# Product with V in a decoder layer: all full-row matmuls of a unit before all half-row ones

### What does this kernel compute?

```python
q = (query @ Wq).reshape(nb, q_len, H, D).transpose(0, 2, 1, 3)   # nb 16, q_len 64, H 32, D 128
v = (value @ Wv).reshape(nb, q_len, KVH, D).transpose(0, 2, 1, 3) # KVH 8, each repeated 4 times
...
scores = jnp.where(mask == 0, jnp.float32(-1000000000.0), scores)
attn = jax.nn.softmax(scores, axis=-1)
x = jnp.einsum('bhqk,bhkd->bhqd', attn, v)
x = x.transpose(0, 2, 1, 3).reshape(nb, q_len, H * D)
return x @ Wo
```

### What does the change do?

The loop over full and half rows becomes the outer one and the loop over the two pairs of banks the inner one. A unit issues eight full-row matmuls (four to TR, four to SC) and then eight half-row ones (four to TR, four to SC). The matmuls, their operands and their number stay. `o_filled` is still raised once for each pair of banks, at the last half-row matmul of that pair.

```diff
-                for r in range(2):
-                    banks = (TR, SC)[r]
-                    for full in (True, False):
+                for full in (True, False):
+                    for r in range(2):
+                        banks = (TR, SC)[r]
                         for i in range(2):
                             for par in range(2):
...
                                 else:
                                     m = pe.matmul(dst, v_low[row_half(par), tile, :], pT[row_half(par), par, :, cols],
                                                   start=False, stop=(i == 1), skip_group_check=True)
-                    m.then_inc(o_filled, 1)
+                        if not full:
+                            m.then_inc(o_filled, 1)
```

### Where does the old version spend its time?

How to read it: one execution, slowest core, us unless ns; L and a number is a source line. 1 busy time by engine, 2 the same in 40 slices (tenths; PEclk the granted TensorE clock), 3 DMA queues, 4 the chain that set the end, 5 groups by cost and what they waited for, 6 DMA issues and landing times.

```text
span 637.9 us, 9691 instructions
## 1 busy us (share of the span) xinstructions
PE 617.0 (97%) x3362; PEld 521.3 (82%) x3362; DVE 512.1 (80%) x860; ACT 268.0 (42%) x462; POOL 138.9 (22%) x109
## 2 busy tenths in 40 slices
PE   5989999999999999999999999999999999999897
PEld 5978798987788888888888888888888888888683
DVE  5788777667988798879778887977888797979875
ACT  4443333353545262544435262633535272454311
POOL 0253505113330203033012303210330303031020
PEclk9999999999999999999999999999999999999797
DMA  9871424327500610430061034006101510400003
GB/s 300 281 193 43 149 68 131 93 106 119 195 1 5 162 66 0 100 130 0 0 164 66 0 59 141 30 0 164 66 0 29 135 66 1 99 0 1 1 2 132
DMA packets 48955, 52.57 MB, mean 82 GB/s; under 512 B 6244, under 2 KB 35172, under 8 KB 48936
## 3 DMA queue, kind: packets, MB, share of 16 engines
q1 hardware_dynamic: 48936, 52.32, 28.7%
HBM read 41.83 MB, written 10.49 MB: 82 GB/s over the span
## 4 chain that ended last, share of the span: by engine, by line
PE 86%; DVE 5%; issue 4%; POOL 2%; DMA 2%; ACT 1%; SPq 0%; DVEq 0%; POOLq 0%; ACTq 0%
PE bank L431 22%; PE bank L433 21%; PE bank L432 21%; PE bank L609 8%; PE bank L437 4%; PE bank L632 3%; PE bank L635 2%; PE bank L704 1%; DVE late L979 1%; POOL wide_lo L1393 1%; DMA raw<-in_L_xattn_Wo 1%; DVE raw L1014 1%; POOL rstd L1398 1%; DMA raw<-in_ctx 1%; PE bank L728 1%
## 5 line engine op out<-in xcount | busy, mean ns | idle before, releaser
L1393 POOL TENSOR_TENSOR wide_lo<-raw,wide_hi 128x512 fp32r<-128x512 f32 x64 | 91.8, 1465 | 346.6 <-ACT wide_hi L763 346.6
L431 PE MATMUL bank<-wide_hi,mid_hi 128*128 128x512 f32 x320 | 125.8, 393 | 1.6 <-DVE rope_tmp L979 1.6
L763 ACT ACTIVATE rope_tmp<-bank 64x512 f32<-64x512 f32 x160 | 95.0, 594 | 74.2 <-PE bank L433 46.3
L432 PE MATMUL bank<-wide_lo,mid_hi 128*128 128x512 f32 x320 | 124.9, 390 | 0.0
L433 PE MATMUL bank<-wide_hi,mid_lo 128*128 128x512 f32 x320 | 124.8, 390 | 0.0
L431 PE MATMUL bank<-xnT_hi,wide_hi 128*128 128x512 f32 x256 | 105.9, 414 | 0.3 <-POOL wide_lo L1393 0.3
L433 PE MATMUL bank<-xnT_hi,wide_lo 128*128 128x512 f32 x256 | 100.3, 392 | 0.0
L432 PE MATMUL bank<-xnT_lo,wide_hi 128*128 128x512 f32 x256 | 99.9, 390 | 0.0
L979 DVE TENSOR_TENSOR xacc<-xacc,bank 128x512 f32<-128x512 f32 (+1 forms) x72 | 47.2, 681 | 32.5 <-PE bank L433 32.5
L431 PEld LDWEIGHTS bank<-wide_hi,mid_hi 128*128 128x128 f32 x320 | 60.4, 189 | 14.5 <-DVE rope_tmp L979 2.2
L433 PEld LDWEIGHTS bank<-wide_hi,mid_lo 128*128 128x128 f32 x320 | 60.3, 188 | 12.7
(11 more groups left out here) (120 smaller groups left out, 921.5 us busy)
## 6 DMA issues: line engine op xcount, KB each, us to landing
v_scratch<-soft SPq DMA_DIRECT2D x32, 256.0 KB, 2.7
raw<-in_L_xattn_Wq SPq DMA_DIRECT2D x8, 1024.0 KB, 8.0
late<-v_scratch SPq DMA_DIRECT2D x32, 256.0 KB, 5.2
raw<-in_L_xattn_Wo SPq DMA_DIRECT2D x8, 1024.0 KB, 5.4
late<-v_scratch SPq DMA_DIRECT2D x8, 512.0 KB, 6.5
raw<-in_ctx SPq DMA_DIRECT2D x8, 256.0 KB, 4.6
q_mem<-in_L_xattn_Wv SPq DMA_DIRECT2D x4, 512.0 KB, 5.8
q_mem<-in_L_xattn_Wk SPq DMA_DIRECT2D x4, 512.0 KB, 6.3
```

Source lines behind the costliest of these rows:

```text
L431: pe.matmul(dst, lhs[0], rhs[0], start=first, stop=False)
L432: pe.matmul(dst, lhs[0], rhs[1], start=False, stop=False)
L763: return act.activation(dst, src, ACT.Copy)
L1393: return pool.tensor_tensor(dst_lo, value, hi.bitcast(F32), ALU.subtract)
```

### How fast was the old version?

| | |
|---|---|
| Timed runs | 636.85, 638.71, 640.61 us (median 638.71) |
| Span of the profiled execution | 637.9 us (no other time of that execution is recorded) |
| PE busy (TensorE matmuls) | 617.0 us, 97% of the span |
| PEld busy (weight loads) | 521.3 us, 82% |
| DVE busy (VectorE) | 512.1 us, 80% |
| ACT busy (ScalarE) | 268.0 us, 42% |
| Mean granted TensorE clock | 0.987 |
| Chain that ended last: PE's share | 86% |
| of it L632 and L635 (`times_v`) | 3% and 2% |

### What was expected?

TensorE was taken to bound the kernel; +0.19 us a unit over 15 units (+2.8 us), less about 0.3 us in the last, gave +2.5 us (+0.4%): 641.2 us, range 636.5 to 643.5.

### What happened to the run time?

Change in run time: +0.38%.

With all full-row matmuls first the kernel took 641.05 us (median of 22 runs) against 638.87 us before (22 runs): 1.0038 times as long, 95% interval 1.0027 to 1.0049. It is slower by 2.2 us by the medians, 2.4 us by the ratio (0.4%); that is clear of the noise, and within half a per cent. The profiled execution has a span of 639.9 us, against 637.9.

What follows compares the result with a forecast made beforehand.

Steps and rivals of the forecast that it cites:

- TensorE's stream sets the time in the attention units: Attention units: the chain of waits is matmuls almost throughout, so any change to TensorE's stream counts in full, 16 times.
- The saving in the product: Product with V: one switch after a half-row group goes, 2.09 us becomes about 1.85 us, -0.24 us a unit.
- The delay of the first pair: First pair of banks complete after twelve matmuls instead of eight; copies and subtractions shift 0.43 us later.
- The slack of the first pair: Between second subtraction's end and output projection's first weight load: 0.24 us left after allowing 0.08 us for the signal.
- The wait holds back the weight load as well as the matmul: Before the output projection: a 0.43 us stall; were only the matmul held, most saving stays, 634.9 us at full saving.
- The sum: Per unit: 0.24 us saved against a 0.43 us stall, net +0.19 us; +2.8 us over 15 units, +2.5 us in all.
- The last unit: Last attention unit, where TensorE waits on other things: gives back about 0.3 us.

### Why was the prediction right, and where its terms were off?

A unit's product with V fills two pairs of PSUM banks; the output projection that follows needs the first pair, copied by ScalarE and split by VectorE. Full rows are matmuls on all 128 rows, half rows those on 64.

The changed kernel took 641.05 us against 638.87 us, 1.0038 times as long (1.0027 to 1.0049); 641.2 us had been forecast. The main cause of the loss is a new wait of TensorE: the first pair of banks is complete 0.48 us later in each unit and had only 0.27 us of slack, while TensorE arrives 0.38 us earlier. So the output projection's first weight load is held back by 0.59 us. That sets TensorE's stream back by 0.48 us, more than the 0.38 us that the new order saves in the product. With the lateness alone, in the old order, the kernel took 644.5 us; with the saving alone, 632.3 us.

- **TensorE's stream sets the time in the attention units: right.** The period of a unit went from 28.55 to 28.68 us. Fourteen such periods grew by 1.83 us together and the step from the 15th unit's product to the last one's by 0.45 us, 2.28 us in all; the span of the profiled execution grew by 2.07 us.
- **The saving in the product: right in kind, too small.** The forecast took one switch between row groups out of the stream, 0.24 us. The change takes out two. The trace of the kernel before has four in a unit: into the first half-row group, out of it, into the second, and out of that into the projection; one long run of each leaves two. Four more full-row matmuls in a run cost 1.05 - 0.56 = 0.49 us instead of 0.67 us, and four more half-row ones 0.66 - 0.43 = 0.23 us instead of 0.43 us; together 0.38 us. The 0.43 us of a half-row group had been taken for the pace of half-row matmuls, when half of it was the switch. With the two switches taken out and the first pair on time, the kernel took 632.3 us, 0.9% less than before.
- **The delay of the first pair: right in kind, a little too small.** A delay of 0.43 us was forecast, the time of a half-row group, and 0.48 us measured: the four matmuls that now stand ahead of it are full-row ones, at 0.49 us. With this delay made 0.65 us and the old order kept, the kernel took 644.5 us, 0.8% more than before: the delay costs time by itself.
- **The slack of the first pair: right.** 0.24 us was forecast. In the changed kernel, and in the run with the delay alone, the first weight load follows the first subtraction by 1.34 us. Before it followed by 1.61 us, so the slack was 0.27 us.
- **The wait holds back the weight load as well as the matmul: right,** and this was the doubt named as the way to a faster kernel. In the unit read, load and matmul both start at 350.01 us, after the gap. What was missed is that 0.11 us of the gap is not lost, since that first matmul starts with its load rather than 0.22 us behind it.
- **The sum.** Forecast: -0.24 + 0.43 = +0.19 us a unit. Measured: -0.38 + 0.59 - 0.11 = +0.10 us up to the second matmul of the output projection, and +0.13 us over the whole period. The matmuls after the gap also start slightly further apart: eight steps take 352.20 - 350.35 = 1.85 us where they took 351.49 - 349.68 = 1.81 us. Two mis-sized terms of opposite sign, the gain too small by 0.14 us and the gap too small by 0.16 us, and the missed 0.11 us left the forecast for a unit (0.19 us) close to the measured 0.13 us; that is in part luck.
- **A second path: missed.** The prediction counted all 15 units alike. In the 15th the late pair also holds back the last unit's scores, because VectorE rotates their queries behind its subtractions and TensorE has only one token tile to project in between. From product to scores this unit takes 6.77 us instead of 6.29 us; the whole delay of 0.48 us counts. Of it 0.30 us is TensorE's wait for the queries.
- **The last unit: not as forecast.** It was to give 0.3 us back. From the product's start to the first matmul of its output projection the traces have 603.73 - 598.94 = 4.79 us instead of 601.97 - 596.84 = 5.13 us, but the clock differed over that stretch, so this is not the order's gain alone. From the last product's start to the end it is 41.0 us in both. Both executions have a stretch of about 6.8 us here in which the granted clock is 1.2 GHz. Before it began within the product (597.1 us, product at 596.84), and after it began 1.6 us behind the product's start (600.5 us), so that more of the output projection fell into it. That this is why nothing was gained was not tried by a run. The forecast total, 15 x 0.19 - 0.3 = 2.5 us, came close to the measured 2.2 to 2.4 us although its parts were off: 14 units cost less than forecast (0.13 us each), the 15th more (0.45 us), and the gain of the last one did not come. How close the total is, is in part luck.

The same order of matmuls is a gain as soon as nothing waits for the late pair. With three of the next queries' projection matmuls moved from ahead of the product to behind it, the changed kernel took 633.1 us instead of 641.05 us, while the same move on the kernel before changed nothing (638.99 against 639.03 us).

### What carries over to other kernels?

When instructions are regrouped on the engine that sets the time, two numbers are needed: what the regrouping saves in the stream, and how much later the first result is announced, against the slack of whoever waits for it. The saving brings the engine to its next wait earlier and so uses up slack too: the gap is delay plus saving less slack (here 0.48 + 0.38 - 0.27 = 0.59 us). Every later consumer of the late result needs the same check; here the queries of the last unit's scores had none to spare. If the gap is positive, put independent work of that length behind the group, or choose an order that removes the same switches and leaves the first result where it was (here full, half, half, full).

### What did the runs show of the hardware?

A switch between matmuls on all 128 rows and matmuls on 64 rows costs TensorE about 0.2 us at full clock; one switch in and one out cost 0.38 us together. Eight full-row matmuls of 256 columns in a run take 1.05 us to the next group's start where four take 0.56 us; eight half-row ones take 0.66 us where four take 0.43 us. Both directions cost alike by the single starts in the trace of the changed kernel. Into half rows the first matmul comes 0.21 us behind the last full-row one instead of the 0.12 us within a run, and the second pair of half-row matmuls comes 0.22 us behind the first instead of 0.12 us. Out of them it is 0.21 us and, to the second 512-column matmul behind, 0.34 us, where 0.11 us lies between two pairs and 0.23 us between two such matmuls. The Trainium skill, page "TensorEngine Tiling (Array Packing)", section "Key Properties", says that a change of the tiling mode drains the TensorE; these traces agree as far as they show it: about 0.2 us is lost at each switch.

Four half-row matmuls inside a run add 0.23 us where four full-row ones add 0.49 us: on the two halves of the rows in turn, with results in two different banks, they start in pairs 0.003 us apart. The same page, section "Key Properties", says that tiles of the array work in parallel; the traces agree, with half-row matmuls at half the time each. In groups of four between two switches little of it was left: 0.43 us a group, close to the 0.49 us of four full-row matmuls.

A weight load that was held back by 0.59 us set TensorE's stream back by 0.11 us less than that: the first matmul behind it started together with its load and not 0.22 us after it (0.34 us from the load to the second matmul instead of 0.45 us). With the load held back by 0.40 us it was 0.34 us as well (352.55 to 352.89).
